# A Mamba block with routed experts: products with C on VectorE, softplus by exp and ln, skip summed by TensorE

### What does this kernel compute?

```python
# per sequence (8 of them, 512 tokens, 128 wide; 256 inner channels, 16 states)
x_dbl = x_conv @ x_proj_w.T
dt = softplus(dt_low @ dt_proj_w.T + dt_proj_b)
def step(h, inp):
    A_bar = exp(dtt[..., None] * A)
    B_bar = (A_bar - 1.0) / safe_A * Bt[:, None, :]
    h = A_bar * h + B_bar * xt[..., None]
    y = einsum('bds,bs->bd', h, Ct) + D * xt
    return (h, y)
y = ys * silu(z)
x = x + y @ out_proj_w.T + out_proj_b
# then layernorm, top-1 routing to 8 experts, a GELU MLP per expert, residual
```

### What was edited?

All 16 states are now multiplied with C (and 1/A) by VectorE. GpSimd adds the four products of a group in three steps, and TensorE adds one term per group, by the identity. Softplus is relu(v) + ln(1 + exp(-|v|)), both functions from one table of ScalarE, the last sum on GpSimd. The skip term: ScalarE computes D - q, GpSimd multiplies it with xc, TensorE adds it to `ysum`, and VectorE's last step multiplies `ysum` with the gate. The placing of rows, the router's and the ranks' matmuls move by one or two slots.

```diff
-            def add_term(n, g, term, tail=False, halves=(0, 1)):
...
-                for h in halves:
-                    weights = ident if term == 1 else diag[:, h, g, :]
-                    nc.tensor.matmul(ysum[:, h, :], weights, prod[(2, 3)[term]][:, h, :],
-                                     start=(g == 0 and term == 0), stop=(g == GROUPS - 1 and term == 1),
+            def add_group(n, g):
+
+                pe.wait_ge(group_added, GROUPS * n + g + 1)
+                if g == 0 and not early(n):
+                    pe.wait_ge(y_ready, n)
+                for h in range(H):
+                    nc.tensor.matmul(ysum[:, h, :], ident, prod[3 + g % 2][:, h, :], start=(g == 0),
+                                     stop=(g == GROUPS - 1), skip_group_check=True).then_inc(summed, 1)
+
+            def add_skip(n, p):
+                pe.wait_ge(skip_ready, n + 1)
+                for h in range(H):
+                    nc.tensor.matmul(ysum[:, h, :], ident, skip[p][:, h, :], start=False, stop=False,
                                      skip_group_check=True).then_inc(summed, 1)
...
-            def softplus_sigmoid(n):
-                nc.scalar.preload_act_table(ACT.Sigmoid)
+            def softplus_exp(n):
                 act.wait_ge(dt_read, 2 * n + 2)
-                nc.scalar.activation(sig[:, :, :], abs_p[:, :, :], ACT.Sigmoid, bias=const("sp_bias")[:, 0:1],
-                                     scale=-1.0).then_inc(sig_ready, 1)
-                nc.scalar.preload_act_table(ACT.Exp)
-
-            def softplus_square(n, i):
...
+                nc.scalar.activation(sig[:, :, :], abs_p[:, :, :], ACT.Exp, scale=-1.0).then_inc(sig_ready, 1)
+
+            def softplus_log(n):
+                act.wait_ge(sig_ready, n + 1)
+                nc.scalar.activation(soft[:, :, :], sig[:, :, :], ACT.Ln, bias=ones[:, 0:1]).then_inc(log_ready, 1)
...
+            def d_minus_q(n, p, h):
+
+                act.wait_ge(q_done, 2 * n + h + 1)
+                if h == 0 and not early(n, 2):
+                    act.wait_ge(y_ready, n - 1)
+                nc.scalar.activation(skip[p][:, h, :], bank[0][:, :], ACT.Identity, bias=d_skip[:, h:h + 1],
+                                     scale=-1.0).then_inc(q_read, 1)
...
-                        nc.scalar.preload_act_table(ACT.Exp)
+                        nc.scalar.preload_act_table_set(EXP_LN)
...
-            def skip_term(n, p, h):
...
-            def softplus_sum(n, p, i):
...
             def times_c(n, s, h):
-                if s not in VEC_STATES:
-                    return
                 dve.wait_ge(scanned, 32 * n + 2 * s + h + 1)
+                g, i = s // 4, s % 4
                 if h == 0:
...
+                        if i == 0:
+                            dve.wait_ge(first_added, GROUPS * n + g)
+                        elif i == 1:
+                            dve.wait_ge(second_added, GROUPS * n + g)
+                        elif i == 2:
+                            dve.wait_ge(group_added, GROUPS * n + g)
                         else:
-                            dve.wait_ge(summed, SUMS * n + 2 * TERMS * g)
+                            dve.wait_ge(summed, SUMS * n + H * (g - 1 if g else -2))
                 at = h * S + s
-                nc.vector.scalar_tensor_tensor(prod[s % 4][:, h, :], dv[h][s % 2][:, :], inv_a[:, at:at + 1],
-                                               c_all[:, s, :], ALU.mult, ALU.mult).then_inc(prod_vec, 1)
+                nc.vector.scalar_tensor_tensor(prod[i if i < 3 else 3 + g % 2][:, h, :], dv[h][s % 2][:, :],
+                                               inv_a[:, at:at + 1], c_all[:, s, :],
+                                               ALU.mult, ALU.mult).then_inc(multiplied, 1)
 
             def finish_y(t, p):
 
-                dve.wait_ge(summed, SUMS * (t + 1) + (4 if isinstance(t, int) and t == NB - 1 else 0))
-                nc.vector.tensor_tensor(y[:, :, :], ysum[:, :, :], skip[p][:, :, :],
-                                        ALU.subtract).then_inc(y_ready, 1)
+                dve.wait_ge(summed, SUMS * (t + 1) + (6 if isinstance(t, int) and t == NB - 1 else 0))
+                dve.wait_ge(in_read, 4 * t + 4)
+                nc.vector.tensor_tensor(y[:, :, :], ysum[:, :, :], gate_z[p][:, :, :], ALU.mult).then_inc(y_ready, 1)
...
-            def gate_last():
...
-            def times_c(n, s):
...
-            def add_pair(n, g):
...
+            def softplus_sum(n, p):
+
+                pool.wait_ge(log_ready, n + 1)
+                if not early(n, 2):
+                    pool.wait_ge(abar_ready, 32 * (n - 1))
+                nc.gpsimd.tensor_tensor(dt[p][:, :, :], soft[:, :, :], relu_p[:, :, :], ALU.add).then_inc(dt_ready, 1)
+
+            def add_first(n, g):
+                pool.wait_ge(multiplied, halves(n, 4 * g + 2))
                 nc.gpsimd.tensor_tensor(prod[1][:, :, :], prod[0][:, :, :], prod[1][:, :, :],
...
+            def add_second(n, g):
...
+            def add_last(n, g):
+                to = prod[3 + g % 2]
+                pool.wait_ge(multiplied, halves(n, 4 * g + 4))
+                pool.wait_ge(second_added, GROUPS * n + g + 1)
+                nc.gpsimd.tensor_tensor(to[:, :, :], prod[2][:, :, :], to[:, :, :], ALU.add).then_inc(group_added, 1)
+
+            def times_x(n, p):
+                pool.wait_ge(q_read, 2 * n + 2)
+                nc.gpsimd.tensor_tensor(skip[p][:, :, :], skip[p][:, :, :], xc[:, :, :], ALU.mult).then_inc(skip_ready, 1)
```

More of the change, by code:

```diff
@@ L65, with halves @@
 FIRST, TAPS_END = AT["w_in"][1], AT["taps"][1]
[L71 to L75, removed]
-RING, LEAD = 8, 3
[L81 to L93, removed]
+GROUPS = S // 4
+SUMS = H * (GROUPS + 1)
+RING, LEAD = 8, 3
+def halves(n, s, h=0):
+    return H * S * n + H * s + h
 def early(n, m=1):
     return isinstance(n, int) and n < m
+EXP_LN = "natural_log_exp_and_others"
 SP_PADS = 5
@@ L186, in program @@
         a_bar = [sb(f"a_bar{i}", [P, L]) for i in range(RING)]
-        k_pool = sb("k_pool", [P, H, L])
-        prod = [sb(f"prod{i}", [P, H, L]) for i in range(4)]
+        prod = [sb(f"prod{i}", [P, H, L]) for i in range(5)]
         y = sb("y", [P, H, L])
@@ L321, in load_c @@
                     sp.sem_inc(wait_carrier)
[L322 to L324 removed]
+                    sp.wait_ge(multiplied, halves(n - 1, 4 * g + 4))
                 src = bass.AP(c_scratch.tensor, (p * S + 4 * g) * L, [[0, P], [1, 4 * L]])
@@ L358, in load_weights @@
                     c_states = -(-((e + 1) * EW - S * TILES * BW) // L)
-                    sp.wait_ge(prod_vec, H * NV * (NB - 1) + vec_halves(c_states))
-                    sp.wait_ge(prod_pool, NP_ * (NB - 1) + pool_before(c_states))
+                    sp.wait_ge(multiplied, halves(NB - 1, c_states))
                 sp.dma_start(w_all[:, e, :], experts_d[e]).then_inc(w_loaded, 16)
@@ L568, in body @@
                         difference(*ahead_of, 1)
[L569 to L574, removed]
+                    if s % 4 == 2 and (s >= 4 or not first):
+                        add_group(*((b, s // 4 - 1) if s >= 4 else (b - 1, GROUPS - 1)))
+                    if t is not None and s == 0:
+                        add_skip(b - 1, 1 - p)
                     if first and s == 0:
@@ L601, in body @@
                         turn_bc(n, t)
-                    if t is not None and s == (10 if last else 12):
+                    if t is not None and s == (10 if last else 13):
                         router(t, n)
@@ L605, in body @@
                         q_matmul(n, 0)
-                    if t is not None and s == (11 if last else 14):
+                    if t is not None and s == (11 if last else 15):
                         ranks(t)
@@ L641, in turn_row @@
                 if starts(k, c, 2):
-                    pe.wait_ge(scanned, 32 * NB - 2)
+                    pe.wait_ge(multiplied, halves(NB - 1, S - 1))
                 else:
@@ L653, in hidden @@
                 else:
-                    pe.wait_ge(prod_vec, H * NV * NB)
+                    pe.wait_ge(multiplied, halves(NB - 1, S))
                 for f in range(FK):
@@ L689, in tiles @@
                             ranks(NB - 1)
-            for i in range(2):
-                pe.wait_ge(prod_vec, H * NV * (NB - 1) + vec_halves(S - 4 + i + 1))
-                for h in range(H):
[L695 to L700, removed]
+            add_skip(NB - 1, 1)
+            for i in range(4):
+                if i == 3:
+                    turn_row(0, 0)
+                    turn_row(0, 1)
+                pe.wait_ge(multiplied, halves(NB - 1, S - 4 + i + 1))
+                for h in range(H):
+                    nc.tensor.matmul(ysum[:, h, :], ident, prod[i if i < 3 else 4][:, h, :], start=False,
+                                     stop=(i == 3), skip_group_check=True).then_inc(summed, 1)
             for k in range(EARLY // FU):
@@ L846, in body @@
                     if n is not None and s == 10:
```

(67 more changed lines are left out.)

125 lines of the change are left out of this document (25 added, 100 removed).

### Where does the old version spend its time?

How to read it: one execution, slowest core, us unless ns; L and a number is a source line. 1 busy time by engine, 2 the same in 40 slices (tenths; PEclk the granted TensorE clock), 3 DMA queues, 4 the chain that set the end, 5 groups by cost and what they waited for, 6 DMA issues and landing times.

```text
span 714.3 us, 11237 instructions
## 1 busy us (share of the span) xinstructions
PE 622.1 (87%) x3704; PEld 461.8 (65%) x3704; DVE 583.0 (82%) x998; ACT 383.4 (54%) x702; POOL 464.9 (65%) x284
## 2 busy tenths in 40 slices
PE   4679987998799879987998799879988787888994
PEld 1256665676667666766676667666766665688993
DVE  4089799789978997899789978997899799675672
ACT  2655674377337733773377337733774340474662
POOL 1274458864798479847984798479847985154563
PEclk9869999999999999999999999999999998999997
DMA  5320042032203220322032203220311052443330
GB/s 169 145 108 0 27 168 75 0 120 74 75 30 120 75 74 30 120 76 75 30 119 76 74 30 117 78 74 30 120 61 74 30 181 70 130 136 98 93 99 15
DMA packets 24949, 58.85 MB, mean 82 GB/s; under 512 B 3118, under 2 KB 17458, under 8 KB 20800
## 3 DMA queue, kind: packets, MB, share of 16 engines
q1 hardware_dynamic: 21376, 50.40, 20.2%
q0 software_dynamic: 3088, 7.39, 3.0%
q10 hardware_dynamic: 432, 0.40, 0.2%
HBM read 49.47 MB, written 9.22 MB: 82 GB/s over the span
## 4 chain that ended last, share of the span: by engine, by line
PE 48%; DVE 22%; issue 12%; ACT 8%; POOL 4%; DMA 4%; DVEq 1%; SPq 0%; POOLq 0%; ACTq 0%
PE dv L539 16%; PE ysum L555 8%; PE bank L416 8%; DVE dv L989 7%; DVE prod L1008 4%; DVE k_pool L989 3%; PE dv L656 2%; PE bank L452 2%; PE ysum L670 2%; PE bank L426 2%; PE bank L444 2%; PE bank L437 2%; DVE dt L978 1%; ACT L778 1%; ACT L774 1%
## 5 line engine op out<-in xcount | busy, mean ns | idle before, releaser
L539 PEld LDWEIGHTS dv<-big,xcT 128*128 128x128 f32 x2048 | 253.8, 198 | 85.6 <-DVE prod L1008 49.4
L539 PE MATMUL dv<-big,xcT 128*128 128x129 f32 (+1 forms) x2048 | 270.9, 285 | 35.7 <-DVE prod L1008 35.7
L989 DVE TENSOR_TENSOR_SCAN dv<-dv,a_bar 128x512 f32<-128x512 f32 x192 | 231.4, 1221 | 38.4 <-PE dv L539 34.3
L814 ACT ACTIVATE a_bar<-dt,neg_a 128x512 f32<-128x512 f32 x256 | 167.6, 713 | 85.4 <-DVE dv L989 51.1
L1008 DVE SCALAR_TENSOR_TENSOR prod<-dv,inv_a,big 128x512 f32<-128x512 f32 x192 | 140.2, 730 | 4.7 <-PE ysum L555 4.7
L1356 POOL TENSOR_TENSOR big<-pack,bc_T 128x2064 f32<-128x2064 f32 x32 | 119.4, 3736 | 24.0 <-DVE bc_T L953 23.9
L1366 POOL TENSOR_TENSOR prod<-k_pool,big 128x1024 f32<-128x1024 f32 x32 | 75.5, 2359 | 88.1 <-DVE k_pool L989 82.8
L1377 POOL TENSOR_TENSOR prod<-prod 128x1024 f32<-128x1024 f32 x31 | 73.1, 2358 | 46.6 <-DVE prod L1008 45.2
L989 DVE TENSOR_TENSOR_SCAN k_pool<-dv,a_bar 128x512 f32<-128x512 f32 x64 | 77.7, 1214 | 5.1 <-PE dv L539 5.1
L1371 POOL TENSOR_TENSOR prod<-prod 128x1024 f32<-128x1024 f32 x31 | 73.3, 2365 | 0.0
L555 PE MATMUL ysum<-prod,diag 128*128 128x512 f32 x128 | 72.3, 650 | 0.0
(11 more groups left out here) (177 smaller groups left out, 786.3 us busy)
## 6 DMA issues: line engine op xcount, KB each, us to landing
big<-c_scratch SPq DMA_DIRECT2D x32, 1024.0 KB, 4.8
big<-experts_d SPq DMA_DIRECT2D x8, 578.0 KB, 4.6
x_in<-x_d SPq DMA_DIRECT2D x8, 256.0 KB, 5.0
x_res<-x_d SPq DMA_DIRECT2D x8, 256.0 KB, 5.0
xcT<-rows_d SPq DMA_DIRECT2D x15, 129.0 KB, 2.1
skip<-rows_d SPq DMA_DIRECT2D x15, 129.0 KB, 2.2
gate_z<-rows_d SPq DMA_DIRECT2D x10, 129.0 KB, 2.1
rows_d<-pad POOLq DMA_DIRECT2D x1, 1032.0 KB
```

Source lines behind the costliest of these rows:

```text
L539: last = nc.tensor.matmul(to[:, j * P:j * P + w], xcT[p][:, j, h * P:(h + 1) * P], delta[:, s, j, 0:w], start=(j == 0), stop=(j == TILES - 1),
L814: nc.scalar.activation(a_bar[(2 * s + h) % RING][:, :], dt[p][:, h, :], ACT.Exp, scale=neg_a[:, at:at + 1]).then_inc(abar_ready, 1)
L989: nc.vector.tensor_tensor_scan(to, dv[h][s % 2][:, :], a_bar[(2 * s + h) % RING][:, :], 0.0, ALU.add, ALU.mult).then_inc(scanned, 1)
```

### How long did it take before?

| | |
|---|---|
| time, median of 3 runs | 717.9 us (717.1 to 719.73) |
| the profiled execution | 716.16 us, its span 714.3 us |
| TensorE matmul busy | 622.1 us (87%) |
| TensorE weight load busy | 461.8 us (65%) |
| VectorE busy | 583.0 us (82%) |
| ScalarE busy | 383.4 us (54%) |
| GpSimd busy | 464.9 us (65%) |
| granted TensorE clock, mean | 0.959 |
| chain that ended last | PE 48%, DVE 22%, issue 12%, ACT 8%, POOL 4%, DMA 4% |
| GpSimd, product with C, 128x1024 | x32, mean 2359 ns |
| GpSimd, sums of products, 128x1024 | x31 and x31, means 2365 and 2358 ns |
| GpSimd, delta, 128x2064 | x32, mean 3736 ns |

### What did the forecast say?

The prediction took VectorE to bound the whole period, at 68 us against about 72. From 718 us it took 28 for seven periods, added 3 for the last sequence and took 1 for the gate: 692 us, range 681 to 708.

### What happened to the run time?

Run time went down by 3.5%.

The changed kernel takes 693.04 us (688.56 to 695.09, 4 runs) against 717.5 us (715.69 to 719.73, 4 runs) for the kernel before: a ratio of 0.965, 95% interval 0.9618 to 0.9683. The profiled execution took 688.56 us, its span 686.7 us.

The account below looks back on a forecast made before the run.

Parts of the forecast that it names:

- About 61 us stay: TensorE in one loop period: eight pairs of accumulating matmuls become five, 5.2 us off its 66.19 us busy.
- no state waits for TensorE by throughput any more: Scan states in the loop period: with TensorE at about 61 us busy, its throughput holds up none of them.
- VectorE's busy time, 65.6 us forecast: VectorE per period: products +5.8 us, skip terms -1.5, softplus steps -2.4, so +1.9 us on 63.66.
- VectorE bounds the whole period now: Loop period: VectorE sets all of it, 67 us at 98% busy, taken as 68 with remaining stalls.
- ScalarE "off the path": ScalarE in each sequence: loses a square and two table loads, gains two short passes, none on the chain of waits.
- 28 us in seven periods: Steady loop of seven sequences: about 4 us saved in each period.
- +3 us at the last sequence: Last sequence: 5.8 us more products with little to set against them, about 3 us added on the path.
- -1 us for the gate: End of the kernel: the separate gate product goes, saving 1.2 us.
- The route to the other side: Loop: GpSimd late with a sum or delta, VectorE keeps 8 us idle per period, 736 us; chance of slower 0.08.

### Why was the prediction right in its time and where its steps failed?

The measured outcome is 693.0 against 717.5 us. Its main cause is the softplus part: with exp and ln on ScalarE and the sum on GpSimd, and nothing else changed, the kernel took 690.0 us (717.1 beside it). With the products and their sums moved alone it took 714.4 us. In the whole change the gain shows elsewhere in the period than with softplus alone. The stretch that TensorE fills falls from 30.7 to 27.3 us, as two pairs of accumulating matmuls (1.72 us each) have gone from it. The other stretch stays at 41 us, as what softplus frees there (40.9 to 37.6 us with softplus alone) is spent on the products that VectorE took over. So the products part brought 3 us by itself and, with the skip term's move, nothing that was measured on top of softplus: a period of 68.3 against 68.7 us, paid back by the last sequence and the experts' stage (207.7 against 201.8 us from ScalarE's eighth copy of `x_dbl` to the end). The skip term's move was not run by itself, nor was the change without its softplus part.

That the total came within 1 us of the forecast is partly luck. The sum held seven periods of VectorE's work; two of its steps failed, and an unforeseen 8.6 us in front of the loop stood in for what the periods fell short of.

Point by point:

- **"About 61 us stay" on TensorE: held.** 61.7 us in a period of 68.3. What followed from it, that no state waits for TensorE by throughput any more, was wrong. TensorE is busy all of its stretch of 27.3 us in the changed kernel too. With three pairs of matmuls put back (5.2 us per sequence) the kernel took 725.1 us, 32 us more, and the period grew from 68.3 to 73.5 us, by 5.2. VectorE has little slack left there (26.0 of 27.3 us), and in the other stretch a block of 3.4 us ahead of the next state's `dv` is felt too, as the two buffers keep TensorE one state ahead and VectorE is busy 40.3 of 41.0 us.
- **VectorE's busy time, 65.6 us forecast, was 66.3 us.** The products and the removed steps had the prices of the rows. About 1.7 us of it is one 128x4 cast that waits for a GpSimd operation (2.33 us against 0.60), which the sum did not hold; that the two figures lie so close is luck by as much.
- **"VectorE bounds the whole period now": half right.** It bounds the stretch with softplus and routing (busy 40.3 of 41.0 us). For the other, TensorE does. The period of 68 us that came out of it was nevertheless 68.3.
- **ScalarE "off the path": this step failed.** In the kernel before, the chain ran through ScalarE's two table loads, sigmoid and square from 304.3 to 309.3 us. With VectorE's two steps taken away (dt was left as the sigmoid plus the relu part) and ScalarE's chain kept, the kernel took 709.4 us; with ScalarE relieved and VectorE's steps kept it took 707.3 us; with both 690.0 us. Six periods of the loop took 424.8 us before and 424.8, 422.4 and 407.9 us in these three. So neither half brings the gain by itself, and a sum of VectorE's busy time alone gives 700 to 706 us for the softplus part, too slow by 10 us or more. Why the halves bring so little is shown in part only. With ScalarE relieved the chain runs over VectorE's two steps; with VectorE relieved it still runs through the table loads, and behind TensorE's wait for ScalarE there the granted clock was 0.67 in four of six periods, and the periods with it came out longer than before (72.7 to 73.0 us against 71.6; the others 70.2). The kernel before had the same wait of 2.10 us and a clock of 1.00 behind it. What decides that is open.
- **The sum by parts.** Forecast: 28 us in seven periods, +3 us at the last sequence, -1 us for the gate. Measured between the profiled spans: -21.8 us in six periods (3.6 each), -8.6 us in front of them, +2.8 us behind. The part in front of them was not in the sum as a term of its own; of its 8.6 us the softplus part alone brings 5.1 (84.6 to 79.5 us) and the products part alone 1.1. These are spans of a run 4.5 us below the median.
- **The route to the other side**, GpSimd late with a sum: did not happen. VectorE's products waited 0.2 us for GpSimd in the whole span; three dependent sums per group of four states fit.

### What carries over to other kernels?

When a stretch has two chains of nearly equal length, taking one away can show far less than half of what both bring: here the halves brought 10 and 8 us and both together 27 us, and in six periods of the loop 2.4, 0.0 and 16.9 us, with the granted clock having its part in the 0.0. Look for the second chain in the waits before you credit an engine's busy time, and before you call any engine with 54% busy time off the path. Work moved off TensorE onto an engine that is as busy pays only as far as that engine was relieved elsewhere in the same stretch.

Look at more than one period. The same stretch of the same kernel differed by 2.9 us between periods in one run here (39.5 and 42.3 us) and by 3.6 in another (42.4 and 46.0), along with the granted clock; that is as much as the effects that were looked for.

### What did the runs show of the hardware?

- **A gap on TensorE can be paid twice, but not each one is.** In the changed kernel TensorE waits 4.6 us for a VectorE product behind the cast, and the next 24 records of `dv` take 5.15 us at a granted clock of 0.56, where 16 take 1.78 in a stretch at full clock (1.8 us for 16 would be 2.7 for 24). In the kernel before, a wait of 2.85 us was followed by eight records in 1.5 to 1.9 us, where 1.16 is usual behind a wait; but behind a wait of 2.10 us the clock stayed at 1.00 in six of six periods. With VectorE's two softplus steps taken away and ScalarE's table loads kept, the same wait of 2.10 us was followed by 10.4 us at a granted clock of 0.67 in four of six periods and of 1.00 in two. The page "TensorE: Matmul & The Clock Gate" of the Trainium skill, section "What's actually happening", says that the array's clock is gated to the lower level by default and that activity releases it. The windows behind the 4.6 us wait agree; those behind the waits of 2.10 us went both ways, and what decided it no run shows.
- **A 128x4 VectorE instruction can wait out a whole GpSimd operation.** Both forms that were tried, the copy with a cast and the maximum of the tile with itself, ended with GpSimd's 128x1024 operation (2.33 us for what takes 0.17 us with GpSimd's operation out of the way, as in the changed kernel's last sequence), while VectorE's small operations with one operand in PSUM, and a reduction of one tensor, ran beside it in 0.2 us each. The page "SBUF — State Buffer" of the Trainium skill, section "SBUF: two separate sides", states that a VectorE operation in a two-port mode, or with two SBUF inputs against a GpSimd operation that reads SBUF, and GpSimd's operation take one shared pair of ports as an exclusive lock for the whole instruction. By that rule the maximum, with its two SBUF inputs, had to wait, and the trace agrees; the copy had to if it ran in a two-port mode, which its 2.33 us suggests and no run here tests. A form of this instruction with its operand in PSUM was not tried.
